# Flamingo block on one Trainium2 core: a new set-up order, and the context's softmax division shared by three engines

**Profiler page.** One profiled execution on the slowest core, in us unless ns is written; L12 is line 12 of the kernel. 1 busy time (PEld: TensorE's weight loads), 2 busy tenths in 40 slices (PEclk: granted clock), 3 DMA queues, 4 the chain that ended last, 5 costly groups with the idle time before them and its releaser, 6 DMA issues.

```text
span 525.7 us, 12113 instructions
## 1 busy us (share of the span) xinstructions
PE 450.8 (86%) x3260; PEld 390.0 (74%) x3260; DVE 486.0 (92%) x3397; ACT 301.5 (57%) x607; POOL 335.8 (64%) x448
## 2 busy tenths in 40 slices
PE   5766577998989898989899998989898989699860
PEld 3435456787979797878788887878797979599860
DVE  2799699999999999999999999999999999984677
ACT  2354455576665656565766665657666565537452
POOL 4683844467675857677676767676767574726754
PEclk9985778999999999999999999999999999989995
DMA  8542100000000000000000000000000000000224
GB/s 239 160 100 81 41 1 1 2 2 2 1 2 2 2 1 2 2 1 2 2 2 2 1 2 2 1 2 1 2 2 1 1 2 2 2 0 1 82 80 160
DMA packets 12866, 13.05 MB, mean 25 GB/s; under 512 B 1152, under 2 KB 12672, under 8 KB 12800
## 3 DMA queue, kind: packets, MB, share of 16 engines
q1 hardware_dynamic: 12800, 12.29, 7.8%
HBM read 8.10 MB, written 4.19 MB: 23 GB/s over the span
## 4 chain that ended last, share of the span: by engine, by line
DVE 81%; POOL 6%; PE 4%; issue 4%; ACT 2%; DMA 1%; SPq 1%; DVEq 0%; POOLq 0%; ACTq 0%
DVE top L509 26%; DVE neg L515 20%; DVE kept L515 19%; DVE negmin L548 8%; PE g_ps L920 2%; DVE st L535 2%; POOL wfl L392 2%; DVE xres L616 2%; DMA brow<-brows_dram 1%; DVE rden L564 1%; DVE mv L585 1%; POOL ve L334 1%; POOL rs L337 1%; PE s_ps L920 1%; DVE st L570 1%
## 5 line engine op out<-in xcount | busy, mean ns | idle before, releaser
L509 DVE MAX8 top<-neg 128x8 f32<-128x77 f32 x1024 | 149.2, 225 | 0.0
L515 DVE MATCH_REPLACE8 neg<-top,neg 128x77 f32<-128x77 f32 x512 | 107.8, 224 | 0.0
L515 DVE MATCH_REPLACE8 kept<-top,neg 128x77 f32<-128x77 f32 x512 | 106.9, 225 | 0.0
L367 POOL TENSOR_TENSOR neg<-neg,negmin 128x1232 f32<-128x1232 f32 x32 | 72.0, 2249 | 14.9 <-DVE negmin L548 14.9
L1038 PEld LDWEIGHTS c_ps<-vbd,probT 128*128 128x128 f32 (+1 forms) x640 | 76.1, 196 | 0.0
L1038 PE MATMUL c_ps<-vbd,probT 128*128 128x51 f32 (+2 forms) x640 | 76.1, 276 | 0.0
L663 ACT ACTIVATE probT<-pt_ps,escale 128x512 f32<-128x512 f32 x64 | 44.6, 698 | 36.3 <-PE pt_ps L882 36.2
L882 PE MATMUL pt_ps<-ident,kept 128*128 128x128 f32 x320 | 50.9, 288 | 9.2 <-ACT kept L718 5.7
L334 POOL TENSOR_SCALAR ve<-mv 128x1 f32<-128x1 f32 x64 | 16.8, 262 | 64.8 <-DVE mv L540 55.6
L969 PE MATMUL s_ps<-kbd,qT 64*128 64x154 f32 (+2 forms) x320 | 57.5, 407 | 0.0
L345 POOL TENSOR_TENSOR xres<-xres,attn 128x256 f32<-128x256 f32 x32 | 23.6, 736 | 52.1 <-ACT attn L713 52.1
(11 more groups left out here) (168 smaller groups left out, 1202.8 us busy)
## 6 DMA issues: line engine op xcount, KB each, us to landing
xres<-x_dram SPq DMA_DIRECT2D x16, 256.0 KB, 2.7
out_dram<-xres SPq DMA_DIRECT2D x16, 256.0 KB, 2.2
hpre<-w_ffn_dram SPq DMA_DIRECT2D x1, 2048.0 KB, 8.8
hpre<-w_attn_dram SPq DMA_DIRECT2D x1, 512.0 KB, 4.4
brow<-brows_dram SPq DMA_DIRECT2D x1, 384.0 KB, 5.0
hpre<-ctxT_dram SPq DMA_DIRECT2D x1, 308.0 KB, 3.0
wa<-w_attn_dram SPq DMA_DIRECT2D x1, 256.0 KB, 3.9
wa<-w_attn_dram SPq DMA_DIRECT2D x8, 32.0 KB, 3.0
```

The lines of the kernel that those rows point to most:

```text
L367: nc.gpsimd.tensor_tensor(neg[:, v], neg[:, v], negmin[:, v].rearrange("p (h o) -> p h o", o=1) .broadcast_to([P, H, NK]), ALU.add).then_i ...
L509: done = nc.vector.max(top[:, h], neg[:, u, h])
L515: done = nc.vector.match_replace(dst[:, u, h], top[:, h], neg[:, u, h], -BIG)
```

**Starting point.**

| what | value |
|---|---|
| median of 3 runs | 527.92 us |
| the profiled execution, its own time | 527.38 us |
| its span | 525.7 us |
| PE busy | 450.8 us (86%) |
| VectorE (DVE) busy | 486.0 us (92%) |
| ScalarE (ACT) busy | 301.5 us (57%) |
| GpSimd (POOL) busy | 335.8 us (64%) |
| mean granted TensorE clock | 0.952 of full |
| share of the chain that ended last | DVE 81%, POOL 6%, PE 4%, issue 4%, ACT 2% |
| between 252 and 284 us, busy of 32 us | PE 30.38, DVE 31.90, ACT 21.94, POOL 20.81 |

**Task.**

```
x: (4, 1024, 256) f32; ctx: (4, 77, 256); 16 heads of 16; topk = 64
qh = heads(layernorm(x) @ wq.T + bq); kh, vh = heads(ctx @ wk.T + bk), heads(ctx @ wv.T + bv)
scores = qh . kh / 4, masked; all but the 64 largest of 77 are dropped
x = x + tanh(g_xattn) * (softmax(scores) @ vh joined @ wo.T + bo)

y = layernorm(x)                       # then a gated recurrence over the batch axis (4 steps)
f, i = sigmoid(y @ w.T + c @ u.T + b);  g = tanh(y @ wc.T + c @ uc.T + bc);  c = f * c + i * g
x = x + tanh(g_ffn) * tanh(y @ wo.T + c_final @ uo.T + bo)
```

**Modification.** The three set-up slots give way to a written-out sequence on each engine. The loads are split and put in another order (the first of x goes out on ScalarE's queue), PE does nine products of zeros first, the statistics of eight tiles are taken ahead of the loop, the keys' blocks are spread by VectorE and the values' by ScalarE, the first tile's minima are found and added in three pieces by VectorE, and the low parts of the weights are made in two portions. In every slot ScalarE now copies the context sums to `ctxs`, VectorE takes the reciprocals from there, and GpSimd does the multiply (`divide`), behind its addition to the scores. On PE the queries of the next pair come ahead of the context's transposes. The first normalisation's deviations are computed by four small GpSimd operations where there were three. The core of the diff:

```diff
-FIRST, LAST = -3, IT + 1
+FIRST, LAST = 0, IT + 1
+
+LN1_GROUPS = ((0, 2), (2, 4), (4, 8)) + tuple((s, s + 1) for s in range(8, T))
+AHEAD = 8
+WARM = 9
+FIRST_PIECES = ((2, 12, H), (0, 0, HB), (1, HB, 2 * HB))
+
+
+def ln1_group(s):
+
+    return next(n for n, (lo, hi) in enumerate(LN1_GROUPS) if lo <= s < hi)
...
+        def load(eng, i):
+            at_least(eng, x_in[i % 4], 16 * (i // 4))
+            eng.dma_start(xres[:, 2 * i:2 * i + 2, :],
+                          x_rows[2 * P * i:2 * P * (i + 1), :].rearrange("(u p) d -> p u d", p=P)
+                          ).then_inc(x_in[i % 4], 16)
...
             sp.dma_start(ctx_in, ctxT.rearrange("(k p) n -> p k n", p=P)).then_inc(ctx_come, 16)
-            sp.dma_start(wkv, w_attn[0:2].rearrange("a (k p) n -> p a k n", p=P)).then_inc(ctx_come, 16)
-            sp.dma_start(col[:], cols.rearrange("p (a k) -> p a k", k=KD)).then_inc(w_in, 16)
-            sp.dma_start(gcol[:], gates).then_inc(w_in, 16)
-
-            load(0)
-            sp.dma_start(mask8, mask.rearrange("p (b n) -> p b n", b=B)).then_inc(w_in, 16)
-            sp.dma_start(brow[:], brows).then_inc(w_in, 16)
-            sp.dma_start(wa[:, 0], w_attn[2].rearrange("(k p) n -> p k n", p=P)).then_inc(wqo_come, 16)
+            sp.dma_start(wkv[:, 0], w_attn[0].rearrange("(k p) n -> p k n", p=P)).then_inc(ctx_come, 16)
+            sp.dma_start(col[:], cols.rearrange("p (a k) -> p a k", k=KD)).then_inc(col_come, 16)
+            sp.dma_start(mask8, mask.rearrange("p (b n) -> p b n", b=B)).then_inc(mask_come, 16)
+            sp.dma_start(wa[:, 0], w_attn[2].rearrange("(k p) n -> p k n", p=P)).then_inc(wq_come, 16)
+            sp.dma_start(wkv[:, 1], w_attn[1].rearrange("(k p) n -> p k n", p=P)).then_inc(wv_come, 16)
+            load(sp, 1)
+            sp.dma_start(gcol[:], gates).then_inc(row_come, 16)
+            sp.dma_start(brow[:], brows).then_inc(row_come, 16)
+            load(sp, 2)
+            load(sp, 3)
+            sp.dma_start(wf, w_ffn.rearrange("a (k p) n -> p a k n", p=P)).then_inc(ffn_come, 16)
             for at, n, first in HEAD_RUNS:
                 for h in range(at, at + n, 2):
                     row, k = h % HC * DH, h // HC
                     sp.dma_start(wa[row:row + 2 * DH, 1, k, :],
-                                 w_attn[3, (first + h - at) * DH:(first + h - at + 2) * DH, :]).then_inc(wqo_come, 16)
-            sp.wait_ge(x_in, 16)
-            load(1)
-            sp.dma_start(wf, w_ffn.rearrange("a (k p) n -> p a k n", p=P)).then_inc(ffn_come, 16)
-            with sp.Fori(2, IT) as i:
-                hold(sp, held, x_in, 16 * i)
-                load(i)
+                                 w_attn[3, (first + h - at) * DH:(first + h - at + 2) * DH, :]).then_inc(wo_come, 16)
+            for i in range(4, IT):
+                load(sp, i)
...
+            def weights_low(ns):
+
+                for n in ns:
+                    pool.wait_ge(wfh_in, n + 1)
+                    nc.gpsimd.tensor_tensor(wfl[:, n], wf[:, n], wfh[:, n].bitcast(F32), ALU.subtract
+                                            ).then_inc(wfl_in, 1)
+
+            def divide(s, v):
+
+                at_least(pool, ctxT_ps, s - 1)
+                pool.wait_ge(rden_in, s + 1)
+                nc.gpsimd.tensor_tensor(ctxn[:, v].rearrange("p (h d) -> p h d", d=DH),
+                                        ctxs[:].rearrange("p (h d) -> p h d", d=DH + 1)[:, :, 0:DH],
+                                        rden[:].rearrange("p (h o) -> p h o", o=1).broadcast_to([P, H, DH]),
+                                        ALU.mult).then_inc(ctxn_in, 1)
+
+            def first_deviations(n):
+
+                lo, hi = LN1_GROUPS[n]
+                pool.wait_ge(ln1_var, hi)
+                nc.gpsimd.tensor_scalar(ve1[:, lo:hi], mv1[:, lo:hi, 1], EPS, None, ALU.add).then_inc(ln1_eps, 1)
+                pool.wait_ge(ln1_eps, n + 1)
+                nc.gpsimd.tensor_tensor(rs1[:, lo:hi], ve1[:, lo:hi], minus_half[:].broadcast_to([P, hi - lo]),
+                                        ALU.pow).then_inc(rs1_in, 1)
+                pool.wait_ge(rs1_in, n + 1)
+                nc.gpsimd.tensor_tensor(nm1[:, lo:hi], mv1[:, lo:hi, 0], rs1[:, lo:hi], ALU.mult).then_inc(ln1_nm, 1)
+                pool.wait_ge(ln1_nm, n + 1)
+                nc.gpsimd.tensor_scalar(nm1[:, lo:hi], nm1[:, lo:hi], -1.0, None, ALU.mult).then_inc(rstd1, 1)
+
...
-                if there(t + 4):
-                    inverse_deviation(t + 4, mv1, ve1, rs1, nm1, ln1_var, ln1_eps, rs1_in, rstd1, xhat_in)
+                if t + AHEAD - 1 in range(AHEAD, T):
+                    first_deviations(ln1_group(t + AHEAD - 1))
                 if u == 0 and there(i - 3, IT):
                     new_state(i - 3)
                 if u == 1 and there(i - 2, IT):
                     old_part_of(i - 2)
+                if t == 2:
+                    weights_low(range(4))
+                if t == 3:
+                    weights_low(range(4, 8))
                 if there(t + 1):
                     s, v = t + 1, 1 - u
-                    at_least(pool, min_in, s + 1)
+                    at_least(pool, min_in, s)
                     nc.gpsimd.tensor_tensor(neg[:, v], neg[:, v],
                                             negmin[:, v].rearrange("p (h o) -> p h o", o=1)
                                             .broadcast_to([P, H, NK]), ALU.add).then_inc(neg_in, 1)
+                if there(t - 1):
+                    divide(t - 1, 1 - u)
                 if there(t + 3):
-                    s = t + 3
-                    hold(pool, held, xhat_in, s + 1)
-                    nc.gpsimd.tensor_tensor(xres[:, bass.ds(s, 1), :], xres[:, bass.ds(s, 1), :],
-                                            tgbo[:].rearrange("p (o d) -> p o d", o=1), ALU.add
-                                            ).then_inc(biased, 1)
+                    add_bias(t + 3)
                 if u == 0 and there(i - 1, IT):
                     state_low(i - 1)
...
-                if u == 1 and slot_is(i, 0):
-
-                    for n in range(8):
-                        pool.wait_ge(wfh_in, n + 1)
-                        nc.gpsimd.tensor_tensor(wfl[:, n], wf[:, n], wfh[:, n].bitcast(F32), ALU.subtract
-                                                ).then_inc(wfl_in, 1)
-
...
+            first_deviations(0)
+            ones()
+            first_deviations(1)
+            pool.wait_ge(row_come, 32)
+            pool.wait_ge(act_set, 1)
+            nc.gpsimd.tensor_scalar(tgbo[:], brow[:, 1], tg[:, 0:1], None, ALU.mult).then_inc(pool_set, 1)
+            pool.wait_ge(pool_set, 13 + KC)
+            for s in range(2):
+                add_bias(s)
+            first_deviations(2)
+            add_bias(2)
...
+            def spread(s):
+
+                dve.wait_ge(x_in[s // 2 % 4], 16 * (s // 8 + 1))
+                at_least(dve, ln1_var, s - 1)
+                nc.vector.bn_stats(st1[:, s % 2], xres[:, s]).then_inc(ln1_stat, 1)
+
+            def variance(s):
+
+                dve.wait_ge(ln1_stat, s + 1)
+                nc.vector.bn_aggr(mv1[:, s], st1[:, s % 2]).then_inc(ln1_var, 1)
+
+            def set_up_keys(b):
+
+                dve.wait_ge(pool_set, 12)
+                for m in range(KD):
+                    dve.wait_ge(keys_sb, m + 1)
+                    c0, c1 = KEY_COLS[m]
+                    nc.vector.tensor_tensor(kbd[:, b, c0:c1], keysT[:, m, b:b + 1, :].broadcast_to([P, c1 - c0, NK]),
+                                            kmask[:, c0:c1].rearrange("p (h o) -> p h o", o=1)
+                                            .broadcast_to([P, c1 - c0, NK]), ALU.mult).then_inc(kbd_set, 1)
+
...
+            def least(n):
+
+                a, h0, h1 = FIRST_PIECES[n]
+                dve.wait_ge(raw0_in, n + 1)
+                nc.vector.tensor_reduce(negmin[:, 0, h0:h1], neg[:, 0, h0:h1], AX.X, ALU.min, negate=True
+                                        ).then_inc(min0_in, 1)
+
+            def from_least(n):
+
+                a, h0, h1 = FIRST_PIECES[n]
+                dve.wait_ge(min0_in, n + 1)
+                return nc.vector.tensor_tensor(neg[:, 0, h0:h1], neg[:, 0, h0:h1],
+                                               negmin[:, 0, h0:h1].rearrange("p (h o) -> p h o", o=1)
+                                               .broadcast_to([P, h1 - h0, NK]), ALU.add)
+
+            nc.vector.memset(warm[:], 0.0).then_inc(warm_set, 1)
+            for s in range(2):
+                spread(s)
+            for s in range(2):
+                variance(s)
...
+            set_up_keys(0)
+            for s in range(2, 4):
+                spread(s)
+                variance(s)
+            set_up_state()
+            set_up_values(0)
+            for b in range(1, B):
+                set_up_keys(b)
+            for s in range(4, AHEAD):
+                spread(s)
+                variance(s)
+            least(0)
+            least(1)
```

(244 more changed lines are left out.)

108 lines of the change are left out of this document (40 added, 68 removed).

**Outcome.** Change in run time: +5.7%.

The changed kernel takes 558.33 us (556.11 to 558.57) against 527.67 us in the same runs: a ratio of 1.0574, with a 95% interval of 1.0553 to 1.0594. It is slower by 30.7 us. The profiled execution took 558.57 us, its span is 556.8 us.

What follows compares the result with a forecast made beforehand. VectorE was taken to have no gaps in the loop (27.7 us a pair, PE busy 95%), with the longer chain as the price. 527.9 + 15 - 2 - 6.5 - 3.5 + 1 gave about 532, said as 531 us; range 510 to 540.

Steps and rivals of the forecast that it cites:

- ten pairs with the late quotient: Pairs where the first normalisation still runs: VectorE waits 2.0 us against 0.6 us saved, +1.5 us a pair, +15 us.
- the other six pairs: Loop pairs besides the ten in which the first normalisation still runs: they save 2 us.
- first MAX8 earlier: Set-up: split loads, earlier statistics and VectorE's own subtraction of minima bring it from 27.05 to about 20.5 us, -6.5 us.
- weights' low parts: Made in two portions, they take away most of a 3.9 us wait: -3.5 us.
- the end: The last tile's longer chain costs 1 us.
- The late quotient: Even tile: GpSimd divides only behind its addition, quotient at 265.6 against 262.4, output product 2.1 us later despite q moved up.
- The step that failed: PE, packed from output product to the odd tile's context product, moves that product's end from 273.99 to near 276.1.
- The multiply's 9 us: The division's multiply leaves VectorE; its next instruction followed 0.28 us behind, so 32 tiles give back 9 us at most.
- The strongest way to the other side: The delayed chain stays within its slack and VectorE alone sets the pair: -9 -6.5 -3.5 +1 gives 510 us.

**Why the prediction missed the size and had one of two causes.**

The forecast was 531 us, 3 us slower, with a range up to 540 us; it came to 558.33 us. The chances were 0.45 for slower and 0.43 for faster, so the sign was hardly forecast. The terms of the sum against the trace (us; tiles are told by the starts of their first MAX8):

| term | said | measured |
|---|---|---|
| ten pairs with the late quotient (tiles 6 to 25) | +15 | +26.2 |
| the other six pairs | -2 | -1.0 in tiles 26 to 30 |
| first MAX8 earlier | -6.5 | -2.9 |
| weights' low parts (tiles 0 to 5) | -3.5 | +4.1 |
| the end | +1 | +4.8 |

The main cause of the measured outcome is the place of the division in GpSimd's order. In ten pairs of tiles, those in which both the gates and the first normalisation run, GpSimd came in the even tile to the division only behind its 2.25 us addition to the scores, so PE's transposes of the context began 13.6 us into the tile where they had begun at 10.7 us, and everything PE did behind them was late, up to the context sums of the odd tile for which VectorE then waited. With the division put ahead of the addition, and nothing else changed, the kernel took 524.1 us in place of 558.3. About half of what this place cost came through a second cause, the lower TensorE clock behind PE's longer wait.

**The late quotient (right).** The prediction said that the quotient queues behind that addition, that moving the queries' products (q) up fills PE's gap but not the delay, and that VectorE would wait for its reciprocals in the odd tile. All three are what was measured: the output product started 1.84 us late where 2.1 was said, and the reciprocals waited 23.8 us in all, in one typical pair 1.84 us where 2.0 was said. That 2.0 was nearly met is luck: where the clock stayed up, the wait was 1.14 us, and where it fell, VectorE had already waited 0.86 us earlier in the tile for GpSimd's addition of the attention output, a wait that the prediction does not have. With the queries put back behind the transposes the kernel took 579.2 us, so the moved q did spare time.

**The step that failed.** "From there PE is packed up to the odd tile's context product, which ended at 273.99 and will end near 276.1": that carries the delay of 2.1 us through PE's work unchanged. It was 1.84 us at the start of that work and 3.57 us at its end. Behind PE's wait, 2.3 us at once where it had been 1.5, the granted clock went from 1.00 to a mean of 0.63 over 4.6 us, and the output product alone took 2.05 us in place of 1.03. In two of the ten pairs the clock did not fall behind the same wait: there the delay was 1.9 to 2.0 us at the end of that work, nearly unchanged as the prediction has it, and the odd tile took 15.1 and 15.2 us in place of 16.7. Sixteen products of zeros in PE's wait kept the clock at 1.00 in all ten pairs and brought the kernel from 558.3 to 543.0 us: 15.4 us, half as much as the 30.7 us lost, is clock, and was no term of the sum. The Trainium skill has the rule, on its page "TensorE: Matmul & The Clock Gate", in "Part 1: The HAM clock gate": "the default state is throttled, and activity releases the throttle". The traces agree in part: the clock was 0.63 behind the idle PE and 1.00 behind the busy one, but also 1.00 behind an equally idle PE in two pairs, and no run shows what sets these two apart. With the clock held the ten pairs lost 12.1 us, less than the 15 said. The clock is not all that failed: 543.0 us is still above 540. The first MAX8, the first six tiles and the end came out 3.6, 7.6 and 3.8 us worse than their terms, 15 us together, as told below.

**The multiply's 9 us (wrong, and hidden by another error).** The prediction took the 0.28 us between the multiply and the next instruction for time that a tile gives back. A tile without waits took 13.87 us after the change and 13.86 before. The multiply and the memset had been covering VectorE's waits for its own results: the aggregate now starts 0.40 us behind the start of its statistics with nothing between them, and the memset 0.17 us later behind the MAX8s than an instruction that does not wait for them. With the statistics and the reciprocal put into these places, a tile took 13.59 us and the kernel 518.8. Only the last tiles, in which the first statistics no longer run, gave it back without that: 13.38 us against 13.70. A slow pair thus lost 1.25 us by the delay alone, close to the forecast 1.5 us, but as a delay of 1.25 us with nothing saved, and not as 2.0 less 0.6. (The sum's 2 us for the other six pairs does not follow from 0.6 us saved in each, which gives 3.6.) The page "VectorE: DVE Perf Modes" of the Trainium skill advises, in "Rules for kernel authors", to minimise the count of operations and not semaphores. Here the measurement differs: one operation fewer saved nothing, and the order of the same operations saved 0.28 us a tile.

**The set-up (sign right, size half).** The first MAX8 was to come 6.5 us earlier, at 20.5 us; it came 2.9 us earlier, at 24.16. Some lines of VectorE of the changed kernel in the last 9 us ahead of it (the statistics and aggregates of four tiles stand from 18.20 on):

```profile
15.39 2.89 DVE L521 TENSOR_TENSOR kbd<-probT,hpre 128x308 f32<-128x308 f32 x6
...
20.37 0.98 DVE L548 TENSOR_REDUCE negmin<-neg 128x4 f32<-128x308 f32 x2
...
23.30 0.94 DVE L537 TENSOR_TENSOR probT<-g_ps,brow 77x128 f32<-77x128 f32 x5
24.16 2.32 DVE L598 MAX8 top<-neg 128x8 f32<-128x77 f32 x16
```

It has no wait from 15.39 us on: keys, statistics of four tiles, minima and values stand in a row. The prediction gave no row for its 20.5 us. In five more runs with the same set-up the first MAX8 came at 23.5 to 25.0 us. With the old division the new set-up made the kernel 4 us faster (523.5 us).

**The weights' low parts (its tile right, the stretch wrong).** The tile that had held the 3.9 us wait took 14.35 us in place of 17.88, as the 3.5 us said. But the tiles beside it grew: tiles 1, 3 and 4 took 15.14, 17.17 and 16.08 us, where before they took 13.46, 13.93 and 13.87, so the first six tiles came out 4.1 us longer. In tiles 3 and 4 most of it is the late division, which, moved ahead of the addition, left them 14.91 and 13.97 us. Tile 1 is not explained: it took 15.56 us with the old division.

**The end (too small).** One microsecond was said, 4.8 were measured. With the division ahead of the addition the end still added 1.9 us, and with the old division 0.2 us. So about 1.7 us go with the longer chain of copy, reciprocal and multiply, and the other 3 us with its late place; neither was followed further.

**The strongest way to the other side.** By it the delay would stay within its slack, at 510 us. It did not in this kernel; with the division ahead of the addition it did, and the time was 524.1 us, not 510: of the 9 us of multiply only 2.4 us came, in tiles 24 to 30, the first MAX8 came 3.6 us earlier and not 6.5, the first tiles gave 1.4 us and not 3.5, and the end took 1.9 us and not 1.

**What to carry to other kernels.**

When work is moved off the busiest engine, look at what stands ahead of it in the order of the engine that takes it, and follow the result to the next engine with the least slack: here PE, 95% busy, stood behind a GpSimd that came 2.9 us later. Price an idle gap of PE twice where it makes the granted clock fall, and look at several rounds of the loop, since it need not fall in each. Before counting a removed instruction as a gain, look whether its neighbours wait for each other's results; if they do, the gain is had only when other work is put between them.

**What the runs showed of the hardware that was not expected.**

- Behind a PE wait of 2.3 us (1.8 us in the first pair) in an otherwise packed loop the granted clock fell in eight of ten pairs, in one of them to a mean of 0.63 over the next 4.6 us, and stayed at 1.00 in two; in the kernel before, a wait of 1.5 us at the same place left 1.00 in all of them. Sixteen bf16 products of 256 columns in the wait, 1.9 us, kept 1.00 in all ten and made the kernel 15.4 us faster.
- On VectorE an aggregate that waits for the statistics ahead of it started 0.40 us behind their start. With a memset and a reciprocal in between it started 0.50 us behind, so the two cost 0.1 us together there.
- GpSimd's multiply of 128x256 elements took 0.62 us and VectorE's 0.37 us, and VectorE's MAX8 kept its 0.224 us beside a busier GpSimd.
